# First layer with token-major keys, a Gram product of their exponentials with x, and outputs behind the next image's keys

## The edit

Keys are now computed token-major beside the queries (one 512-column product gives 256 keys and 256 queries) and copied to SBUF without their bias. Their maximum over tokens is collected on VectorE as the tiles come, folded, turned, reduced, spread over all partitions by a product with ones, and subtracted on GpSimd; ScalarE takes the exponentials. Their product with x itself, token by token and with a column of ones for the sum (`gram`), takes the place of values and context; the normalized result is turned and multiplied with the value weights. x comes a second time from DRAM in token-major order, and once more for the addition. The outputs of image n - 1 are computed between the keys and the Gram product of image n. In the second layer, half of the low parts of x1 and the sums of the keys are placed elsewhere on VectorE. At the end, the x1 of two more images is loaded ahead.

The removed lines of the first layer stand in the kernel above and are left out here.

```diff
+            for n in range(NIMG):
+                if n < NIMG - 1:
+                    sp.wait_ge(kq_filled, pair(n + 1, 0))
+                if n < NIMG - 2:
+                    sp.dma_start(xraw[:, n % 2], dram["x"][n + 2]).then_inc(raw_in[n % 2], 16)
+                if n == NIMG - 2:
+                    sp.wait_ge(x_out[0], 16)
+                    sp.dma_start(x1_first[:], dram["x1"][0]).then_inc(x1_in, 16)
+                if n:
+                    sp.wait_ge(x1_done, pair(n, 0))
+                    sp.dma_start(dram["x1"][n - 1], xs[:]).then_inc(x_out[(n - 1) % 2], 16)
+                    sp.wait_ge(x_out[(n - 1) % 2], 16 * ((n - 1) // 2 + 1))
+                    sp.dma_start(xs[:], dram["x"][n]).then_inc(xs_in, 16)
+                if n < NIMG - 1:
+                    sp.wait_ge(gram_done, n + 1)
+                    sp.dma_start(xT[:, :, 0:C], dram["xT"][n + 1]).then_inc(xT_in, 16)
+            sp.wait_ge(x1_done, pair(NIMG, 0))
+            sp.dma_start(dram["x1"][NIMG - 1], xs[:]).then_inc(x_out[(NIMG - 1) % 2], 16)
...
+            def token_major(n, g):
+                if n == 0:
+                    pieces = -(-(g + 1) * PAIR // PIECE)
+                    pe.wait_ge(hi_ready, pieces)
+                    pe.wait_ge(lo_ready, pieces)
+                elif g == 0:
                     pe.wait_ge(hi_ready, (n + 1) * PIECES)
                     pe.wait_ge(lo_ready, (n + 1) * PIECES)
+                    pe.wait_ge(diag_ready, CT * n)
+                    pe.wait_ge(row_ready, n)
+                wait_count(pe, k_copied, pair(n, g) - 1)
+                wait_count(pe, q_added, pair(n, g) - 1)
+                for t in range(2):
+                    for kc in range(CT):
+                        tokens = slice((2 * g + t) * P, (2 * g + t + 1) * P)
+                        mm = product3(kq[:, slot(n, g) + t, :], tuple(x[:, n % 2, kc, tokens] for x in (xhi, xlo)),
+                                      tuple(w[:, kc, :] for w in (whi, wlo)), kc == 0, kc == CT - 1)
+                mm.then_inc(kq_filled, 1)
+            def turn_maxima(n):
+                pe.wait_ge(k_folded, n + 1)
+                pe.wait_ge(k_copied, pair(n, NPAIR - 1))
+                pe.wait_ge(q_added, pair(n, NPAIR - 1))
+                for h in range(CT):
+                    mm = nc.tensor.transpose(kq[:, slot(n, NPAIR), h * P:(h + 1) * P], kfold[:, h * P:(h + 1) * P], ident[:])
+                mm.then_inc(k_turned, 1)
+            def spread_maxima(n):
+                pe.wait_ge(diag_ready, CT * (n + 1))
+                nc.tensor.matmul(kq[:, slot(n, NPAIR) + 1, 0:C], ones[:], diag[:].rearrange("p h k -> p (h k)"),
+                                 start=True, stop=True, skip_group_check=True).then_inc(row_filled, 1)
+            def gram(n, g):
+                pe.wait_ge(k_exp, pair(n, g) + 1)
+                if g == 0:
+                    pe.wait_ge(xT_in, 16 * (n + 1))
+                    wait_count(pe, x1_done, pair(n, 0))
+                for t in range(2):
+                    for h in range(CT):
+                        mm = nc.tensor.matmul(kx[:, h, 0:C + 1], kT[:, 2 * g + t, h * P:(h + 1) * P], xT[:, 2 * g + t, :],
+                                              start=(g == 0 and t == 0), stop=(g == NPAIR - 1 and t == 1), skip_group_check=True)
+                if g == NPAIR - 1:
+                    mm.then_inc(gram_done, 1)
+            def turn_gram(n):
+                pe.wait_ge(gn_ready, CT * (n + 1))
+                wait_count(pe, qnlo_ready, pair(n, 0))
+                for kc in range(CT):
+                    for h in range(CT):
+                        mm = nc.tensor.transpose(ep[:, 0, (CT * kc + h) * P:(CT * kc + h + 1) * P],
+                                                 gn[:, h, kc * P:(kc + 1) * P], ident[:])
+                mm.then_inc(gT_filled, 1)
+            def context(n):
+                pe.wait_ge(gT_ready, n + 1)
+                for h in range(CT):
+                    for kc in range(CT):
+                        mm = nc.tensor.matmul(ep[:, 1, h * P:(h + 1) * P], wv[:, kc, h * P:(h + 1) * P], gT[:, kc, h * P:(h + 1) * P],
+                                              start=(h == 0 and kc == 0), stop=(h == CT - 1 and kc == CT - 1), skip_group_check=True)
+                mm.then_inc(ctx_filled, 1)
...
+            def outputs(n, nxt):
+                turn_queries(n, 0)
+                turn_queries(n, 1)
                 for g in range(NPAIR):
+                    x1_group(n, g)
+                    if nxt and g == 0:
+                        turn_maxima(n + 1)
+                    if nxt and g == 2:
+                        spread_maxima(n + 1)
+                    if g + 2 < NPAIR:
+                        turn_queries(n, g + 2)
+            for n in range(NIMG):
                 for g in range(NPAIR):
+                    token_major(n, g)
+                    if n == 0 and g == 0:
+                        pe.wait_ge(w_in, 16 * NW)
+                        pe.wait_ge(ones_set, 2)
+                    if n and g == 0:
+                        turn_gram(n - 1)
+                    if n and g == 1:
+                        context(n - 1)
+                    if n and g == 3:
+                        merge(n - 1)
+                if n:
+                    outputs(n - 1, True)
+                else:
+                    turn_maxima(n)
+                    spread_maxima(n)
+                for g in range(NPAIR):
+                    gram(n, g)
+            turn_gram(NIMG - 1)
+            context(NIMG - 1)
+            merge(NIMG - 1)
+            outputs(NIMG - 1, False)
...
+            def copy_keys(n, g):
+                act.wait_ge(kq_filled, pair(n, g) + 1)
+                wait_count(act, gram_done, n)
+                pairs = kq[:, slot(n, g):slot(n, g) + 2, 0:C]
+                nc.scalar.copy(kT[:, 2 * g:2 * g + 2, :], pairs).then_inc(k_copied, 1)
+            def copy_row(n):
+                act.wait_ge(row_filled, n + 1)
+                wait_count(act, k_shifted, pair(n, 0))
+                nc.scalar.copy(row[:, 0], kq[:, slot(n, NPAIR) + 1, 0:C]).then_inc(row_ready, 1)
+            def exp_keys(n, g):
+                act.wait_ge(k_shifted, pair(n, g) + 1)
+                nc.scalar.activation(kT[:, 2 * g:2 * g + 2, :], kT[:, 2 * g:2 * g + 2, :], ACT.Exp).then_inc(k_exp, 1)
+            def normalize_gram(n):
+                act.wait_ge(rk_ready, n + 1)
+                wait_count(act, gT_filled, n)
+                for h in range(CT):
...
+            for n in range(NIMG):
+                if n:
+                    normalize_gram(n - 1)
                 for g in range(NPAIR):
+                    copy_keys(n, g)
+                    if n and g == 0:
+                        copy_gram(n - 1)
+                    if n and g == 3:
+                        merged(n - 1)
                     if g >= 2:
+                        exp_q(n, g - 2)
+                    if n + 1 < NIMG and 4 <= g < 4 + PIECES:
+                        high(n + 1, g - 4)
+                if n:
+                    for g in range(3):
+                        high_q(n - 1, g)
+                copy_row(n)
+                if n:
+                    for g in range(3, 5):
+                        high_q(n - 1, g)
+                    for g in range(5, NPAIR):
+                        exp_keys(n, g - 5)
+                        high_q(n - 1, g)
+                for g in range(4 if n else 0, NPAIR):
+                    exp_keys(n, g)
                 for g in range(NPAIR - 2, NPAIR):
...
+            def shift_keys(n, g):
+                pool.wait_ge(row_ready, n + 1)
+                pool.wait_ge(k_copied, pair(n, g) + 1)
+                keys = kT[:, 2 * g:2 * g + 2, :]
+                nc.gpsimd.tensor_tensor(keys, keys, row[:].to_broadcast([P, 2, C]), ALU.subtract).then_inc(k_shifted, 1)
+            def normalize_q(n, g):
+                pool.wait_ge(q_recip, pair(n, g) + 1)
+                nc.gpsimd.tensor_tensor(queries(n, g), queries(n, g), qrc[:, g % 2].rearrange("p (h o) -> p h o", o=1).to_broadcast(
+                    [P, 2 * HEADS0, HD0]), ALU.mult).then_inc(q_ready, 1)
+            for n in range(NIMG):
+                if n + 1 < NIMG:
+                    for s in range(PIECES):
+                        low(n + 1, s)
                 for g in range(NPAIR):
+                    shift_keys(n, g)
+                for g in range(NPAIR):
+                    normalize_q(n, g)
 
...
+            def max_keys(n, g):
+                dve.wait_ge(k_copied, pair(n, g) + 1)
+                if g == 0:
+                    return
+                if g == 1:
+                    wait_count(dve, k_folded, n)
+                else:
+                    dve.wait_ge(k_maxed, (NPAIR - 1) * n + g - 1)
+                first = kT[:, 0:2, :] if g == 1 else kmx[:]
+                nc.vector.tensor_tensor(kmx[:], first, kT[:, 2 * g:2 * g + 2, :], ALU.max).then_inc(k_maxed, 1)
```

(194 more changed lines are left out.)

346 lines of the change are left out of this document (128 added, 218 removed).

## The program it belongs to

```python
keys    = (Wk x + bk)  -> (n, 8 heads, 32, 2304)
queries = (Wq x + bq)  -> (n, 8 heads, 32, 2304)
values  = (Wv x + bv)  -> (n, 8 heads, 32, 2304)
keyS    = softmax(keys, axis=tokens)
queryS  = softmax(queries, axis=channels of the head)
context = einsum('nhkp,nhvp->nhkv', keyS, values)
attended = einsum('nhkv,nhkp->nhvp', context, queryS)
x1  = Wp attended + bp + x
# second layer
qkv = w_qkv x1;  qkv_ms = [qkv, pointwise(depthwise5x5(qkv))]
y   = w_proj relu_linear_attention(qkv_ms)
out = batchnorm(y over images and tokens) + x1
```

## The kernel as it stood

| | us |
|---|---|
| median of three runs (2247.62 to 2252.7) | 2250.73 |
| profiled execution: own time | 2251.85 |
| its span | 2250.1 |
| TensorE busy in the span | 2059.1 (92%) |
| VectorE busy | 1423.8 (63%) |
| ScalarE busy | 867.5 (39%) |
| GpSimd busy | 646.4 (29%) |

### Its profile

One profiled execution on the slowest core, in us unless ns is written; L12 is line 12 of the kernel. 1 busy time (PEld: TensorE's weight loads), 2 busy tenths in 40 slices (PEclk: granted clock), 3 DMA queues, 4 the chain that ended last, 5 costly groups with the idle time before them and its releaser, 6 DMA issues. The chain is left out here.

```text
span 2250.1 us, 33698 instructions
## 1 busy us (share of the span) xinstructions
PE 2059.1 (92%) x13448; PEld 1517.5 (67%) x13448; DVE 1423.8 (63%) x2052; ACT 867.5 (39%) x1841; POOL 646.4 (29%) x511
## 2 busy tenths in 40 slices
PE   8999999999897999999999999999999999999810
PEld 7888898888774666666666666766766666666500
DVE  6667776677248765948667575684857659480452
ACT  5444544444443423423433342343334234234142
POOL 1223312231324422522522242252243226221000
PEclk9999999999998999999999999999999999999855
DMA  3220122210677756764865776586486667647588
GB/s 124 85 85 17 69 85 85 85 74 12 232 268 267 250 199 239 261 225 172 288 230 203 266 265 210 194 292 216 167 303 237 209 238 252 228 172 263 237 340 373
DMA packets 144475, 450.91 MB, mean 200 GB/s; under 512 B 7744, under 2 KB 106688, under 8 KB 120000
## 3 DMA queue, kind: packets, MB, share of 16 engines
q1 hardware_dynamic: 143168, 429.89, 53.6%
q10 hardware_dynamic: 1152, 18.87, 2.0%
HBM read 273.95 MB, written 174.78 MB: 199 GB/s over the span
## 5 line engine op out<-in xcount | busy, mean ns | idle before, releaser
L791 PE MATMUL cv<-work,wc 128*64 128x288 f32 x4608 | 622.3, 415 | 15.9 <-issue 12.0
L1153 POOL TENSOR_TENSOR wc<-taps 128x512 f32<-128x512 f32 x288 | 366.3, 1299 | 499.4 <-PE cv L791 492.0
L791 PEld LDWEIGHTS cv<-work,wc 128*64 128x64 f32 x4608 | 308.3, 137 | 258.9 <-issue 51.5
L1233 DVE SCALAR_TENSOR_TENSOR spun<-work,spun 128x1152 f32<-128x1152 f32 x240 | 379.0, 1584 | 0.0
L1227 DVE STREAM_SHUFFLE spun<-work 128x1152 f32<-128x1152 f32 x240 | 347.9, 1456 | 0.1
L1015 ACT ACTIVATE work<-cv 128x288 f32<-128x288 f32 x384 | 157.6, 410 | 475.3 <-PE cv L791 473.6
L770 PE MATMUL pj<-x1hi,w1hi 128*128 128x288 f32 x768 | 237.3, 309 | 29.2 <-issue 24.3
L993 ACT COPY work<-pj 128x288 f32<-128x288 f32 x384 | 154.1, 401 | 232.4 <-PE pj L772 232.4
L772 PE MATMUL pj<-x1hi,w1lo 128*128 128x288 f32 x768 | 230.2, 300 | 0.0
L771 PE MATMUL pj<-x1lo,w1hi 128*128 128x288 f32 x768 | 229.0, 298 | 0.0
L420 POOL TENSOR_TENSOR qs<-qs,qrc 128x512 f32<-128x512 f32 x72 | 75.2, 1049 | 402.1 <-DVE qrc L474 402.1
(11 more groups left out here) (128 smaller groups left out, 3406.0 us busy)
## 6 DMA issues: line engine op xcount, KB each, us to landing
work<-scratch_padded SPq DMA_DIRECT2D x48, 1306.0 KB, 6.9
scratch_padded<-work SPq DMA_DIRECT2D x48, 1300.0 KB, 6.2
work<-scratch_padded SPq DMA_DIRECT2D x48, 1299.5 KB, 9.9
scratch_phases<-work SPq DMA_DIRECT2D x96, 576.0 KB, 4.6
work<-scratch_phases SPq DMA_DIRECT2D x64, 576.0 KB, 5.4
x<-scratch_x SPq DMA_DIRECT2D x9, 2304.0 KB, 11.2
scratch_x<-xs SPq DMA_DIRECT2D x8, 2304.0 KB, 6.9
q<-scratch_phases SPq DMA_DIRECT2D x32, 576.0 KB, 5.5
```

The lines of the kernel that those rows point to most:

```text
L791: mm = nc.tensor.matmul(cv[64 * b:64 * b + 64, j % 2, :PLANE], wc[:, 2 * j + b, dy].rearrange("p c o -> p (c o)"), window, start=(dy == 0) ...
L1153: op = nc.gpsimd.tensor_tensor(wc[:, blocks, dy], taps[:, u % 2, blocks, 0:DIM].rearrange("p g (c o) -> p g c o", o=1).to_broadcast([P, HB ...
L1233: nc.vector.scalar_tensor_tensor(out=spun[:, t % 2], in0=kc[:, piece], scalar=1.0, in1=spun[:, t % 2], op0=ALU.mult, op1=ALU.mult, accum_o ...
```

## Forecast, written ahead of the run

The prediction took TensorE to bound the first layer and transfers the end. Gains of 25 to 30 us in the first layer, 11 us at the end and perhaps 5 us in the second layer led to 2206 us, range 2180 to 2230.

## Timing with the edit

New time over old: 0.9966, so close to no change.

| | before | after |
|---|---|---|
| median of 14 runs, us | 2251.22 | 2243.70 |
| ratio, 95% interval | | 0.9966 [0.9958, 0.9974] |
| profiled span, us | 2250.1 | 2241.8 |
| end of the first layer (last addition of x), us | 571.5 | 599.5 |
| second layer, from there to the statistics, us | 1574.8 | 1541.9 |

The three lower rows are read from the two timelines: the end of the last addition of x, and the start of the batch statistics. The first layer of the kernel before thus ends at 571.5 us, later than the 560 us or so named ahead of the prediction. The differences add up to the span's change: +28.0 - 32.9 - 3.4 = -8.3 us. The small gain is what a large loss and a larger gain leave.

The account below looks back on a forecast made before the run.

Parts of the forecast that it names:

- TensorE's sum: First layer, per image: key products, turns and context removed, Gram product and smaller work added; net about -6.4 us.
- The waits priced at 2.5 us before the outputs and 1.3 us before the Gram product: First layer: first output group waits for a turn and two copies; Gram product waits for the last x addition.
- 51 us: First layer: TensorE's net saving of about 6.4 us an image, taken over eight images, before losses.
- 8 us at the two ends: First layer: the first image's shift and exponentials and the last image's outputs stand alone, some 8 us lost.
- 5 us forecast: Second layer: moving half the low parts to VectorE and the sums forward may give 5 us.
- 11 us forecast: End, bound by transfers: two 2.36 MB loads of x move into the queues' idle stretch, 2 x 5.5 us gained.
- The feared hand-offs: First layer: 72 output groups each waiting 1.2 us more for VectorE or ScalarE add 86 us, kernel about 2290 us.

## Review

### Why the prediction was wrong

**The main cause.** The kernel came out at 2243.7 us where 2206 was forecast, because the rebuilt first layer took 28 us more, not 25 to 30 us less. In it GpSimd computes the low parts of the next image's x (what is left of x after rounding) while VectorE shifts queries and takes running maxima of keys. Those two VectorE operations read two SBUF tensors, and beside the GpSimd operation they take up to 2.81 and 3.11 us in place of 0.69. With the low parts taken off GpSimd and replaced by a ScalarE copy (their subtraction left out), the kernel took 2191.7 us: 52 us less, with an image every 64.9 us in place of 71.8 to 74.7 us.

The first layer alone came out some 55 us worse than forecast, the end 8 us worse, and the second layer 28 us better. That the kernel is faster at all, as forecast, is therefore luck: it is so by the second layer, to which the forecast gave 5 us. With that layer's two moved low parts put back on GpSimd the kernel took 2273.0 us, more than the 2251.2 us before.

- **TensorE's sum was right, and the gain set down from it in part by luck.** The prediction removed 12.6 us of key products and 13 us of turns and context from an image and added 19 us, net -6.4 us. Without the collision an image has 60.93 us of busy TensorE where one of 69.8 us had held 68.23, a net of -7.3 us; the Gram product took 15.5 us where 17 were estimated. The waits priced at 2.5 us before the outputs and 1.3 us before the Gram product measured 1.6 and 1.1 us there, and one of 1.3 us was not foreseen. The first layer then ends at 545.9 us (571.5 before), 25.6 us earlier, in the forecast's 25 to 30 us. But those 25 to 30 us do not follow from its own terms: 51 us, less 3.8 us of waits an image and 8 us at the two ends, leave 13 to 16 us.
- **The step that failed: VectorE's operations were priced at the length they had before.** The prediction took 0.68 us for 512 elements from a row of an addition that reads PSUM, and counted as losses only waits for copies and additions at the stage borders. What GpSimd does beside each operation it put at nothing. In the old order the low parts ran beside operations that read PSUM, which kept their 0.68 us; the new one moved them beside a shift and a new maximum, both with two SBUF inputs. The stretching adds up to 47.7 us of VectorE time over the layer (25.6 in the maxima, 22.1 in the shifts, each operation's time less 0.69 us).
- **Two SBUF inputs make the difference, not VectorE's load.** When only the maximum's new input was read from PSUM in place of its SBUF copy, its mean fell from 1.216 to 0.683 us and the kernel took 2208.5 us, 35 us less. The Trainium skill says this in "SBUF — State Buffer", section "Who interferes with whom": a VectorE instruction with two SBUF inputs contends with a GpSimd instruction that reads SBUF, and one with at most one SBUF input, outside VectorE's faster 2-port modes, doesn't. The traces agree: beside the same three GpSimd operations in a row, 2.81 us for the shift against 0.68 us for the addition that reads PSUM.
- **TensorE's clock made the wait dearer than itself.** Behind the stretched pair TensorE idled 3.86 us, and the granted clock fell from 1.00 to 0.50, from 2.4 to 1.2 GHz; another 3 us of idling came before the outputs, and the clock was 0.87 over that stage. TensorE was busy 65.4 us for work that took 60.9 us at full clock. Of the 9.7 us that this image lost, about 4.5 us are thus slower work and 5.2 us longer waits. The forecast kept the clock of 1.00 that the old, almost gapless layer had.
- **Moving the collision is not enough.** With the low parts held back until the maxima were folded, the kernel took 2216.4 us, not the 2185 that I had expected of this run: two small multiplications by a scalar column, which read SBUF and write SBUF, went from 0.48 to 2.85 us together, and TensorE waited 1.81 us for them. The Trainium skill, in "SBUF — State Buffer", section "Who interferes with whom", names `tensor_scalar` among the operations that can enter a 2-port mode and then contend. The 2.85 us beside GpSimd and 0.48 us without it agree; that these two ran in such a mode no trace shows.
- **The second layer was mis-sized: 5 us forecast, 32.9 us measured.** The prediction had the right place and no row for it. Before, the first projection of the next image waited 1.75 and 1.89 us for low parts that GpSimd made late, and a stretch at clock 0.50 followed. With two of them on VectorE one wait of 0.90 us is left, and an image takes 187.2 us in place of 191.2 us. With these parts put back on GpSimd (and the weights between them split again) the second layer took 29.9 us more and the kernel 2273.0 us. With the old first layer and the new rest the kernel took 2217.7 us, so the gain doesn't hang on the new first layer. The rest is about the size of the first image's longest wait, which fell from 11.97 us to 8.1 us and was 8.1 us too with the parts put back; the earlier sums were not tried alone.
- **The end was mis-sized: 11 us forecast, 3.4 us measured.** Two loads did move into the idle stretch of the queues. But afterwards only one load had a free buffer; the queues then mostly idle again (busy 0.23 of the time from 2147 to 2156 us) until the first store, which leaves 14.6 us behind the start of the statistics in both kernels. So only the loads that had still been under way at that store before seem to have been worth something. This is read from the traces; no run was made for it.
- **The feared hand-offs did not matter.** They were the forecast's way to a slower kernel, 1.2 us for each of 72 output groups. In the changed kernel TensorE's waits in the outputs are 3.0 and 1.3 us for the whole image, without the collision 1.6 and 1.3 us.

### What to carry to other kernels

Before an operation is moved to another stage, look up what GpSimd runs beside it there, and where its inputs lie: an operation with two SBUF inputs on VectorE, beside a long GpSimd operation that reads SBUF, can take about as long as that one, here four times its own length. Put long GpSimd work beside VectorE operations that read PSUM, or let one of VectorE's inputs come from PSUM when the data is there anyway. And when a change covers several stages, price each by its own waits: here 28 us lost, and 33 and 3 us won, lay behind a difference of 7.5 us.

### What the hardware showed unexpectedly

- Two VectorE multiplications by a scalar column, with one SBUF tensor of 128 elements each, took 2.85 us in place of 0.48 beside GpSimd's low parts: not only operations with two tensors are held up. Two operations with scalar columns on one element each, just before and beside a low part too, kept their 0.46 us.
- What GpSimd does beside it matters too: a VectorE subtraction of 1152 elements from two SBUF inputs took 2.22 us beside GpSimd operations that read SBUF, and 1.36 us beside a GpSimd memset.
- The length of one TensorE wait did not settle its clock. In the changed kernel's key stage waits of 3.84 to 3.86 us were followed by a fall of the granted clock from 1.00 to 0.50 in all six images, and the waits of 2.6 to 3.0 us before the outputs in four of six. With the maximum reading PSUM, waits of 1.4 us left it at 1.00, and the waits of 2.0 us that came next were followed by 0.50 in three of seven images.
